# An early-fusion layer on one core: new order tables for every engine, and GpSimd adds eps to the variances in front of its powers

## The chip, the core and the metric

The kernel runs on one core of a Trainium2 chip. The core has five engines that run their own instruction lists in order and wait for one another on semaphores: TensorE (PE in the profile), VectorE (DVE), ScalarE (ACT), GpSimd (POOL) and SyncE (SP), which issues the DMAs. The metric is the device time of one execution in microseconds (us); before the change the median of three runs is 1886.95 us (1885.29 to 1888.73).

## The reference, cut to what matters

There are 8 batch items. Each goes through an attention-free token mixer, is joined with 128 text tokens (256 + 128 = 384 rows of 256 columns), and goes through a Mamba block and a mixture of 8 experts that is applied twice:

```
h = _L0_tok_ref(x, ...)                      # exp(k)*v and exp(k) mixed by exp(w_bias), out_w, residual, layernorm
h = concatenate([h, txt], axis=1)            # 384 rows
h = h + mamba_block(layernorm(h))            # conv of 4 taps, silu, softplus, a scan over 384 steps with 16 states,
                                             # gate, W_out, residual, layernorm (gamma, beta)
h = h + experts(layernorm(h))                # twice: z += sum_e combine_e * w2_e(silu(w1_e(rmsnorm(z))))
```

Every layernorm needs `1 / sqrt(var + eps)`, and the second pass over the experts `1 / sqrt(mean(z*z) + eps)`.

## The kernel before, in words

Three batch items are in flight at a time: the token mixer of item i, the Mamba block of item i - 1 and the experts of item i - 2. The work is cut into named stages, and for each engine a table of stage names, written out by hand as text, fixes the order in which it runs them. `START` holds the run-in of three items, `PERIOD` one item of steady state, and `order(engine)` walks both; `-` and `+` behind a name shift its item. The stages themselves only wait on semaphores, so the tables decide who stands behind whom.

The stages that the prediction speaks of, with the line numbers of the profile before:

- Token mixer: `project`, `mix` (PE, L418), `tok_kv` (DVE, L734), `tok_y` (DVE, L740 to L743: add, reciprocal, multiply), `turn_mixed` (PE, L447, transposes), `mix_out` (PE, L455 and L458), `tok_stats` (DVE, from L749), `pow1` (POOL, L1017), `tok_norm` (DVE, L759 to L769), `pow2` (POOL, L1020), `tok_x2` (DVE, L773), `turn_x2` (PE, L467), `beta` (POOL, L1023).
- Mamba: `widen_x` and `widen_z` (PE), `conv` (DVE, L786), `dbc`, `delta`. Then 16 states: `cast.s` (PE, BC and PICK) puts one row of B into MP, `db.s.0` and `db.s.1` (DVE, L847) multiply it in, `decay.s` (ACT, L660) makes the factor DA, `scan.s.0` and `scan.s.1` (DVE, L857) run the recurrence for two halves of the channels, `c_times.s` and `sum.s` (POOL, L1030 and L1040) multiply by C and add to Y. `finish.0` and `finish.1` (DVE, L866, L868, L870) do the last state and the gate. `mamba_out` (PE, L518, L520), `out_stats` (DVE, L874 to L880), `pow3` (POOL, L1043), `out_norm` (DVE, L887 to L894), `pow4` (POOL, L1046), `z` and `zn.0` (DVE, L912, L902).
- Experts: 16 passes n, each with `up.n.0`, `up.n.1` (PE, HP, 12 matmuls each), `silu.n.0` to `silu.n.3` (ACT, L678), `down.n.0` to `down.n.2` (PE, YP, 4 matmuls each) and `add.n.0` to `add.n.2` (DVE, L981). Between passes 7 and 8: `square` (ACT, L684), `ms` (DVE, L897), `pow_z` (POOL, L1050), `zn.1` (DVE, L906), `turn_z.1` (PE, L531), `low.1` (DVE, L917), `logits`, `shift.1`, `weigh.1` (DVE, small operations).

HP has two slots, YP four. So `up` waits for the `silu` before the last one, and `down` for the `add` of two slots before.

ScalarE's Exp (tok_exp, decay, lg_exp) and Silu (silu, u, sz) lie in different tables; the compiler puts an ACT_TABLE_LOAD wherever the order goes from one to the other.

In front of each power the variance plus eps is made by DVE, and the power, a GpSimd operation, waits for it:

```
v.tensor_scalar(VE1[:, :], MV_T[:, 0:LB, 1], LN_EPS, None, ALU.add).then_inc(var1, 1)      # L751
g.tensor_tensor(RSTD1[:, :], VE1[:, :], HALF[:, 0:LB], ALU.pow).then_inc(rstd1, 1)         # L1017
```

Of the kernel before, what the change touches and what calls it, by code (L numbers as in the profile page):

```python
# [13 lines left out]
P = 128  # L14
# [56 lines left out]
        project.1++ down.5.0 down.5.1 up.6.1 down.5.2 up.7.0 project.2++ cast.6+ down.6.0 up.7.1 down.6.1
        project.3++ cast.7+ down.6.2 down.7.0 mix.0++ cast.8+ down.7.1 down.7.2 mix.1++ turn_mixed++ turn_z.1.0
        turn_z.1.1 turn_z.1.2 cast.9+ mix_out++ up.8.0 logits.1 up.8.1 cast.10+ up.9.0 down.8.0 up.9.1 down.8.1
        down.8.2 up.10.0 down.9.0 up.10.1 turn_x2.0++ up.11.0 cast.11+ turn_x2.1++ down.9.1 down.9.2 cast.12+
        down.10.0 up.11.1 cast.13+ up.12.0 down.10.1 down.10.2 cast.14+ down.11.0 down.11.1 up.12.1 down.11.2
# [1054 lines left out]
```

## Time and profile before

| | |
|---|---|
| median of 3 runs | 1886.95 us (1885.29 to 1888.73) |
| the profiled execution | 1886.55 us, of which the span shown in the trace is 1884.7 us |
| busy: PE, DVE, ACT, POOL | 1581.5, 1386.7, 1006.1, 907.5 us |
| mean granted clock of TensorE | 0.926 of 2.4 GHz |

The table is read so: no engine is busy all the time, and PE is the nearest to it. In steady state the program repeats itself every 212 us, once for each item, so a wait that comes once in this period comes six times in the run (items 1 to 6), and the ends of the run are to be looked at by themselves.

### The profile page before, as it was taken

How to read it: one execution, taken by the hardware profiler on the slowest of the kernel's cores; microseconds unless marked ns; L12 is line 12 of the kernel's file. 1: busy time of each engine (PE TensorE's matmuls, PEld its weight loads, DVE VectorE, ACT ScalarE, POOL GpSimd, SP SyncE). 2: the span in 40 equal slices, each digit the busy share in tenths (PEclk: the TensorE clock that was granted, in tenths of full speed). 3: DMA queues.
4: the chain of work that ended last, by engine and by line, in shares of the span. 5: the costliest groups of instructions: out<-in, count | busy, mean ns of one | idle time of the engine just before them, and what ended most of it. 6: DMA issues, size and time to landing. Idle time of an engine off the chain costs nothing. (4 is left out here: it accounts for less than half of the span.)

```text
span 1884.7 us, 21962 instructions
## 1 busy us (share of the span) xinstructions
PE 1581.5 (84%) x7792; PEld 1122.7 (60%) x7792; DVE 1386.7 (74%) x2137; ACT 1006.1 (53%) x1613; POOL 907.5 (48%) x309
## 2 busy tenths in 40 slices
PE   4533289889988999889988999889997899799989
PEld 2212157656665666656665666656665666567766
DVE  4497968987689867997689867997689867884121
ACT  0672259643875367643875367643874367542221
POOL 0478707770286507770286507771286507870000
PEclk8665689989998999999998999999998999899999
DMA  8201000100000000100000000000000000000000
GB/s 302 66 21 27 17 10 22 30 17 10 18 26 22 13 19 21 30 18 10 18 26 22 13 18 22 27 20 10 18 23 18 14 18 21 23 17 9 1 1 9
DMA packets 28424, 49.30 MB, mean 26 GB/s; under 512 B 3722, under 2 KB 24716, under 8 KB 28060
## 3 DMA queue, kind: packets, MB, share of 16 engines
q1 hardware_dynamic: 28316, 47.91, 8.3%
q8 instruction: 62, 1.02, 0.2%
q14 instruction: 46, 0.38, 0.1%
HBM read 44.36 MB, written 3.54 MB: 25 GB/s over the span
## 5 line engine op out<-in xcount | busy, mean ns | idle before, releaser
L418 PE MATMUL YP<-W,HH 128*128 128x256 f32 x3072 | 709.9, 380 | 3.9 <-DVE Z L981 3.9
L1030 POOL TENSOR_TENSOR ST<-ST,CB 128x1536 f32<-128x1536 f32 x120 | 413.3, 3445 | 472.1 <-DVE ST L857 472.0
L418 PEld LDWEIGHTS YP<-W,HH 128*128 128x128 f32 x3072 | 576.0, 190 | 104.8 <-ACT HH L678 12.7
L418 PE MATMUL HP<-ZNT,W 128*128 128x384 f16 x3072 | 556.1, 333 | 24.8 <-ACT HH L678 18.9
L857 DVE TENSOR_TENSOR_SCAN ST<-DA,MP 128x768 f32<-128x768 f32 x256 | 448.6, 1752 | 23.8 <-ACT DA L660 4.1
L678 ACT ACTIVATE HH<-HP,UNSCALE 128x384 f32<-128x384 f32 x512 | 283.4, 579 | 326.0 <-PE HP L418 221.8
L418 PEld LDWEIGHTS HP<-ZNT,W 128*128 128x128 f16 x3072 | 301.5, 100 | 241.9 <-ACT HH L678 32.7
L1040 POOL TENSOR_TENSOR U<-U,ST 128x1536 f32<-128x1536 f32 x120 | 412.7, 3439 | 9.4
L660 ACT ACTIVATE DA<-DEL,CHAN 128x383 f32<-128x383 f32 x512 | 271.8, 602 | 95.6 <-DVE ST L857 94.9
L847 DVE TENSOR_TENSOR MP<-DU,MP 128x768 f32<-128x768 f32 x256 | 245.7, 960 | 93.8 <-PE MP L418 80.4
L981 DVE SCALAR_TENSOR_TENSOR Z<-YP,COMB,Z 128x256 f32<-128x256 f32 x384 | 166.0, 476 | 142.4 <-PE YP L418 140.0
L678 ACT ACT_TABLE_LOAD x92 | 118.0, 1283 | 39.0 <-PE YP L418 37.8
L418 PE MATMUL MP<-X2T,WIN 128*128 128x384 f32 x256 | 102.9, 534 | 27.9 <-DVE ST L786 13.4
L418 PE MATMUL MP<-BC,PICK 128*128 128x384 bf16 x128 | 46.8, 366 | 81.0 <-DVE MP L847 80.3
L613 ACT ACTIVATE ST<-MP,CHAN 128x384 f32<-128x384 f32 x32 | 21.5, 671 | 129.4 <-PE MP L418 125.1
L418 PEld LDWEIGHTS MP<-X2T,WIN 128*128 128x128 f32 x256 | 50.3, 206 | 62.6 <-issue 30.8
L1043 POOL TENSOR_TENSOR RSTD<-VE,HALF 128x3 f32<-128x3 f32 x8 | 6.9, 862 | 149.9 <-DVE VE L879 149.9
L418 PEld LDWEIGHTS MP<-BC,PICK 128*128 128x128 bf16 x128 | 13.2, 103 | 109.0 <-DVE MP L847 103.7
L660 ACT ACT_TABLE_LOAD x59 | 75.7, 1283 | 1.1
L786 DVE SCALAR_TENSOR_TENSOR ST<-MP,CHAN,ST 128x383 f32<-128x383 f32 (+2 forms) x96 | 58.7, 614 | 14.5 <-ACT ST L613 12.2
L467 PE MATMUL MP<-IDENT,EK 128*128 128x128 f32 x48 | 11.6, 369 | 50.6 <-DVE EK L773 49.7
L518 PE MATMUL MP<-WOUT,SZ 128*128 128x256 f32 x192 | 47.4, 391 | 7.2 <-DVE SZ L870 7.2
(153 smaller groups left out, 1262.1 us busy)
## 6 DMA issues: line engine op xcount, KB each, us to landing
CB<-rows_c SPq DMA_DIRECT2D x128, 192.0 KB, 3.0
HH<-in_w SPq DMA_DIRECT2D x16, 512.0 KB, 4.5
W<-in_w SPq DMA_DIRECT2D x1, 4096.0 KB, 17.4
out_h<-Z SPq DMA_DIRECT2D x8, 384.0 KB, 2.6
X<-in_x SPq DMA_DIRECT2D x8, 256.0 KB, 3.7
WIN<-in_w_in SPq DMA_DIRECT2D x1, 1024.0 KB
H<-in_txt SPq DMA_DIRECT2D x8, 128.0 KB, 2.0
ROW<-in_rows SPq DMA_DIRECT2D x1, 512.0 KB
```

Source lines behind the costliest of these rows:

```text
L418: return nc.tensor.matmul(out_, lhsT, rhs, start=(k == 0), stop=(k == n - 1))
L467: mm = nc.tensor.transpose(MP[:, 3, tb * P:(tb + 1) * P], X2[:, tb, kb * P:(kb + 1) * P], IDENT[:, :])
L518: nc.tensor.matmul(mamba_out(tb), SZ[:, m, own], WOUT[:, m, :], start=(m == 0), stop=False)
L613: a.activation(CONV[:, m, :], MP[:, WIDE[m], 0:T], ACT.Identity, bias=CHAN[:, m, C_CONVB:C_CONVB + 1], scale=CHAN[:, m, TAPS - 1:TAPS]).th ...
L660: ins = a.activation(DA[:, n % DAS, m, 1:], DEL[:, m, 1:], ACT.Exp, scale=CHAN[:, m, C_A + s:C_A + s + 1])
L678: a.activation(HH[:, n % 2, fb, :], HP[:, fb % 2, 0:T], ACT.Silu, scale=UNSCALE[:, 0:1]).then_inc(silued, 1)
L786: ins = v.scalar_tensor_tensor(out=CONV[:, m, j:], in0=xin[:, 0:T - j], scalar=CHAN[:, m, TAPS - 1 - j:TAPS - j], in1=CONV[:, m, j:], op0= ...
L847: v.tensor_tensor(DB.rearrange("p (m t) -> p m t", m=HM), DU[:, own, :], MP[:, 2, 0:T].unsqueeze(1).to_broadcast([P, HM, T]), ALU.mult).th ...
L857: v.tensor_tensor_scan(wide(ST[:, s % RING, own, :]), wide(DA[:, n % DAS, own, :]), DB, 0.0, ALU.mult, ALU.add).then_inc(scanned, 1)
L981: v.scalar_tensor_tensor(out=z[:, tb, :], in0=y_out(c), scalar=COMB[:, n // E, tb, n % E:n % E + 1], in1=z[:, tb, :], op0=ALU.mult, op1=AL ...
L1030: g.tensor_tensor(ST[:, s % RING], ST[:, s % RING], CB[:, n % CBS, :].unsqueeze(1).to_broadcast([P, M, T]), ALU.mult).then_inc(hc_made, 1)
L1040: g.tensor_tensor(Y[:, :, :], Y[:, :, :], ST[:, s % RING], ALU.add).then_inc(y_summed, 1)
```

## The change

The tables of all engines are replaced. The sets of stages are the same, but for `ms`, which is gone from DVE. DVE no longer adds eps to the variances (five small operations an item, L751, L769, L879, L893, L894) nor makes the mean square (L897). The aggregates signal GpSimd directly, and GpSimd does these six operations itself in front of its powers, with a new constant tile EPS, and waits on its own semaphore between the two. The lines of the changed kernel stand a few numbers off from those of the kernel before. Cut to its core:

```diff
-        up.0.1 up.1.0 down.0.0 up.1.1 down.0.1 up.2.0 down.0.2 widen_z.1+ down.1.0 up.2.1 widen_z.2+ up.3.0
+        up.0.1 up.1.0 down.0.0 up.1.1 down.0.1 up.2.0 down.0.2 down.1.0 up.2.1 down.1.1 up.3.0 widen_z.1+
...
-            def aggregate(mv, stat, blocks):
+            def aggregate(mv, stat, blocks, var):
 
                 dve.wait_ge(v_chain, links[0])
                 for tb in range(blocks):
-                    step(v.bn_aggr(mv[:, tb, :], stat[:, tb, :]))
-                dve.wait_ge(v_chain, links[0])
+                    v.bn_aggr(mv[:, tb, :], stat[:, tb, :]).then_inc(var, 1)
...
+            v.memset(EPS[:, :], LN_EPS).then_inc(set_up, 1)
...
-                    aggregate(MV_T, STAT_T, LB)
-                    v.tensor_scalar(VE1[:, :], MV_T[:, 0:LB, 1], LN_EPS, None, ALU.add).then_inc(var1, 1)
+                    aggregate(MV_T, STAT_T, LB, var1)
...
-                    aggregate(MV_B[:, 1], STAT_B, TB)
-                    step(v.tensor_scalar(VE4[:, 0, :], MV_B[:, 1, :, 1], 1.0 + RMS_EPS, LN_EPS * RMS_EPS, ALU.mult, ALU.add))
-                    v.tensor_scalar(VE4[:, 1, :], MV_B[:, 1, :, 1], LN_EPS, None, ALU.add).then_inc(var4, 1)
-                elif stage == "ms":
-                    dve.wait_ge(squared, TB * (i + 1))
-                    v.tensor_scalar(SSE[:, :], SS[:, :], 1.0 / D, RMS_EPS, ALU.mult, ALU.add).then_inc(ms_made, 1)
+                    aggregate(MV_B[:, 1], STAT_B, TB, var4)
...
                 if stage == "pow1":
-                    pool.wait_ge(var1, i + 1)
+                    pool.wait_ge(var1, LB * (i + 1))
+                    g.tensor_tensor(VE1[:, :], MV_T[:, 0:LB, 1], EPS[:, 0:LB], ALU.add).then_inc(eps1, 1)
+                    pool.wait_ge(eps1, i + 1)
                     g.tensor_tensor(RSTD1[:, :], VE1[:, :], HALF[:, 0:LB], ALU.pow).then_inc(rstd1, 1)
...
                 elif stage == "pow4":
-                    pool.wait_ge(var4, i + 1)
+                    pool.wait_ge(var4, TB * (i + 1))
+                    g.tensor_scalar(VE4[:, 0, :], MV_B[:, 1, :, 1], 1.0 + RMS_EPS, LN_EPS * RMS_EPS, ALU.mult, ALU.add)\
+                        .then_inc(q_from, 1)
+                    g.tensor_tensor(VE4[:, 1, :], MV_B[:, 1, :, 1], EPS[:, :], ALU.add).then_inc(eps4, 1)
+                    pool.wait_ge(q_from, i + 1)
+                    pool.wait_ge(eps4, i + 1)
...
                 elif stage == "pow_z":
-                    pool.wait_ge(ms_made, i + 1)
+                    pool.wait_ge(squared, TB * (i + 1))
+                    g.tensor_scalar(SSE[:, :], SS[:, :], 1.0 / D, RMS_EPS, ALU.mult, ALU.add).then_inc(rms_from, 1)
+                    pool.wait_ge(rms_from, i + 1)
```

Three places in the order of the steady state. On DVE, in the token mixer of an item, from the end of `tok_y.0` (L743, in the changed kernel L741) on; L847 is db, L857 scan, L981 add, L897 ms, L906 zn.1. Before:

```order
L743 TENSOR_TENSOR SG<-SG,MP 128x256
L847 TENSOR_TENSOR MP<-DU,MP 128x768
L981 SCALAR_TENSOR_TENSOR Z<-YP,COMB,Z 128x256 x2
L857 SCALAR_TENSOR_TENSOR ST<-DA,MP 128x768
L897 TENSOR_SCALAR SSE<-SS 128x3
L740 SCALAR_TENSOR_TENSOR SG<-SG,MP 128x256
```

And after the change, where L844 is db, L972 add and L738 the begin of `tok_y.1`:

```order
L741 TENSOR_TENSOR SG<-SG,MP 128x256
L972 SCALAR_TENSOR_TENSOR Z<-YP,COMB,Z 128x256 x2
L844 TENSOR_TENSOR MP<-DU,MP 128x768
L738 SCALAR_TENSOR_TENSOR SG<-SG,MP 128x256
L740 RECIPROCAL SG<-SG 128x256
```

The scan and `ms` are gone from between `tok_y.0` and `tok_y.1`; the scan now stands ahead of `tok_y.0`, and the db that is left is that of the other half of the state.

On PE, the stretch from `turn_z.1` to the first `turn_x2` (L467, in the changed kernel L465) and a little on; HP is up, YP from W is down, MP from BC is cast. Before:

```order
L418 MATMUL HP<-ZNT,W 128x384 x12
L418 MATMUL YP<-W,HH 128x256 x8
L418 MATMUL HP<-ZNT,W 128x384 x12
L418 MATMUL YP<-W,HH 128x256 x4
L418 MATMUL HP<-ZNT,W 128x384 x12
L467 MATMUL MP<-IDENT,EK 128x128 x3
L418 MATMUL HP<-ZNT,W 128x384 x12
L418 MATMUL MP<-BC,PICK 128x384
L467 MATMUL MP<-IDENT,EK 128x128 x3
L418 MATMUL YP<-W,HH 128x256 x8
```

And after the change:

```order
L416 MATMUL HP<-ZNT,W 128x384 x12
L416 MATMUL YP<-W,HH 128x256 x12
L416 MATMUL HP<-ZNT,W 128x384 x12
L416 MATMUL YP<-W,HH 128x256 x4
L465 MATMUL MP<-IDENT,EK 128x128 x3
L416 MATMUL MP<-BC,PICK 128x384
L416 MATMUL HP<-ZNT,W 128x384 x12
L465 MATMUL MP<-IDENT,EK 128x128 x3
L416 MATMUL YP<-W,HH 128x256 x4
```

One more `down` (`down.9.1`, four matmuls) stands ahead of the first `turn_x2`, and the cast behind it comes ahead of the `up`.

On ACT, the stretch from the exponential of the first routing (`lg_exp.0`, PR) to the first decays of an item; L678 is silu, L645 sz, L660 decay (each x4). Before:

```order
L671 ACTIVATE PR<-LG 128x36
L660 ACTIVATE DA<-DEL,CHAN 128x383 x4
L678 ACT_TABLE_LOAD
L678 ACTIVATE HH<-HP,UNSCALE 128x384 x4
L645 ACTIVATE SZ<-MP 128x384
L660 ACT_TABLE_LOAD
L660 ACTIVATE DA<-DEL,CHAN 128x383 x8
```

And after the change, in numbers of lines two lower:

```order
L669 ACTIVATE PR<-LG 128x36
L676 ACT_TABLE_LOAD
L676 ACTIVATE HH<-HP,UNSCALE 128x384 x2
L643 ACTIVATE SZ<-MP 128x384
L658 ACT_TABLE_LOAD
L658 ACTIVATE DA<-DEL,CHAN 128x383 x4
L676 ACT_TABLE_LOAD
L676 ACTIVATE HH<-HP,UNSCALE 128x384 x2
```

Each pair of silus now stands between two decays, with a table load ahead of each. From `lg_exp.0` to `tok_exp.3` there are 16 loads before and 22 after, and 8 decays before and 9 after.

## Rows read from the trace of the kernel before

Columns of a window: start:end, length, then busy time and (instructions) of PE, PE's weight loads, DVE, ACT and POOL, then the granted clock (share of 2.4 GHz), the DMA share and GB/s. Columns of a timeline: start, duration, engine, line, operation, out<-in, shape, how many in a row, and in brackets the idle time before and what ended it. Of a row that stands for several instructions, the duration is that of all of them.

**Rows 1.** Windows: run-in, one period, the stretch after the last period

```profile
0.00:244.60 244.60, 101.33 (x239) 55.17 (x240) 167.37 (x204) 93.04 (x156) 127.59 (x50) 0.65 0.24 83
657.50:869.60 212.10, 191.49 (x976) 137.76 (x975) 172.02 (x264) 125.50 (x200) 111.33 (x37) 0.98 0.07 20
1508.00:1884.70 376.70, 342.80 (x1797) 251.59 (x1795) 192.69 (x361) 160.73 (x261) 111.85 (x37) 0.97 0.04 12
```

**Rows 2.** PE's waits in 657.5:869.6: in total, times, longest

```profile
PE MP L447 <- DVE SG L743: 5.1, 1, 5.1
PE MP L467 <- DVE EK L773: 4.6, 1, 4.6
```

**Rows 3.** Windows: the period in three parts

```profile
648.99:766.93 117.94, 113.10 (x577) 82.27 (x577) 83.19 (x140) 82.09 (x127) 47.87 (x16) 1.00 0.06 18
768.65:811.56 42.91, 32.27 (x180) 23.59 (x178) 41.44 (x74) 19.77 (x36) 25.66 (x11) 0.92 0.09 24
811.56:861.09 49.53, 44.40 (x216) 31.24 (x217) 45.65 (x50) 23.20 (x37) 36.08 (x11) 0.97 0.06 17
```

**Rows 4.** Timeline of DVE around tok_y and tok_stats

```profile
772.47 0.95 DVE L847 TENSOR_TENSOR MP<-DU,MP 128x768 f32<-128x768 f32 x1
774.12 1.74 DVE L857 TENSOR_TENSOR_SCAN ST<-DA,MP 128x768 f32<-128x768 f32 x1
775.78 1.27 DVE L897 TENSOR_SCALAR SSE<-SS 128x3 f32<-128x3 f32 x1
788.02 2.16 DVE L751 TENSOR_SCALAR VE<-MV_T 128x2 f32<-128x2 f32 x1
```

**Rows 5.** Timeline of POOL: first and last operation of five states

```profile
814.90 3.45 POOL L1030 TENSOR_TENSOR ST<-ST,CB 128x1536 f32<-128x1536 f32 x1 [1.49 <-DVE ST L857]
846.12 3.43 POOL L1040 TENSOR_TENSOR U<-U,ST 128x1536 f32<-128x1536 f32 x1
```

**Rows 6.** Groups by line: busy, mean ns, idle before

```profile
L870 DVE TENSOR_TENSOR SZ<-U,SZ 128x768 f32<-128x768 f32 x16 | 15.3, 958 | 0.6
L1023 POOL TENSOR_TENSOR H<-H,ROW 128x768 f32<-128x768 f32 x8 | 14.5, 1815 | 48.0 <-DVE EK L773 48.0
L1043 POOL TENSOR_TENSOR RSTD<-VE,HALF 128x3 f32<-128x3 f32 x8 | 6.9, 862 | 149.9 <-DVE VE L879 149.9
L660 ACT ACTIVATE DA<-DEL,CHAN 128x383 f32<-128x383 f32 x512 | 271.8, 602 | 95.6 <-DVE ST L857 94.9
```

**Rows 7.** Windows: the granted clock behind the two long waits

```profile
777.55:784.35 6.80, 4.59 (x18) 4.21 (x18) 6.56 (x9) 2.60 (x5) 3.40 (x3) 0.50 0.07 19
811.67:815.07 3.40, 3.40 (x12) 1.86 (x13) 3.15 (x4) 1.99 (x3) 1.91 (x2) 0.50 0.00 0
```

**Rows 8.** Timelines of DVE and PE around mamba_out

```profile
857.73 1.91 DVE L786 SCALAR_TENSOR_TENSOR ST<-MP,CHAN,ST 128x383 f32<-128x383 f32 x3
859.55 0.87 DVE L981 SCALAR_TENSOR_TENSOR Z<-YP,COMB,Z 128x256 f32<-128x256 f32 x2
863.46 0.43 DVE L874 BATCH_NORM_STATS2 STAT_B<-MP 128x6 f32<-128x256 f32 x1 [1.22 <-PE MP L520]
864.14 0.48 DVE L880 SCALAR_TENSOR_TENSOR ZN<-MP,MV_B,ROW 128x256 f32<-128x256 f32 x1
...
854.32 1.53 PE L418 MATMUL MP<-X2T,WIN 128*128 128x384 f32 x4 [1.81 <-DVE ST L786]
861.09 1.89 PE L518 MATMUL MP<-WOUT,SZ 128*128 128x256 f32 x8
863.26 1.89 PE L518 MATMUL MP<-WOUT,SZ 128*128 128x256 f32 x8
```

**Rows 9.** Window lg_exp.0 to tok_exp.3, and ScalarE at its first load

```profile
698.11:764.95 66.84, 62.62 (x316) 45.50 (x315) 51.13 (x76) 54.15 (x86) 43.79 (x13) 1.00 0.07 19
...
700.37 1.28 ACT L678 ACT_TABLE_LOAD   x1
701.66 1.05 ACT L678 ACTIVATE HH<-HP,UNSCALE 128x384 f32<-128x384 f32 x2
```

More of the change, by code:

```diff
@@ L71 @@
[L71 to L75, printed above, removed]
@@ L102 @@
+        silu.1.2+ silu.1.3+ y_init++ lg_exp.0+ silu.2.0+ silu.2.1+ sz.0++ decay.0++ silu.2.2+ silu.2.3+ sz.1++
     """,
@@ L111 @@
-        scan.12.0 tok_x2+ db.12.1 scan.12.1 db.13.0 scan.13.0 db.13.1 scan.13.1 db.14.0 scan.14.0 db.14.1
-        scan.14.1 db.15.0 scan.15.0 db.15.1 scan.15.1 conv.0+ conv.1+ conv.2+ finish.0 finish.1 conv.3+
-        out_stats.0 out_stats.1 out_stats.2 out_norm bc+ xb.0+ z zn.0.0 zn.0.1 zn.0.2 xb.1+ xb.2+ low.0 xb.3+
-        ope+ shift.0 del+ db.0.0+ weigh.0 add.0.0 add.0.1 add.0.2 add.1.0 scan.0.0+ db.0.1+ scan.0.1+ add.1.1
-        add.1.2 db.1.0+ scan.1.0+ db.1.1+ scan.1.1+ add.2.0 add.2.1 db.2.0+ scan.2.0+ add.2.2 add.3.0 db.2.1+
@@ new lines @@
+        db.7.1 scan.7.1 tok_y.0+ db.8.0 scan.8.0 tok_y.1+ db.8.1 scan.8.1 db.9.0 scan.9.0 tok_stats+ db.9.1
+        scan.9.1 db.10.0 scan.10.0 db.10.1 scan.10.1 db.11.0 scan.11.0 tok_norm+ db.11.1 scan.11.1 tok_x2+
+        db.12.0 scan.12.0 db.12.1 scan.12.1 db.13.0 scan.13.0 db.13.1 scan.13.1 db.14.0 scan.14.0 db.14.1
+        scan.14.1 db.15.0 scan.15.0 db.15.1 scan.15.1 conv.0+ conv.1+ finish.0 finish.1 conv.2+ conv.3+
+        out_stats.0 out_stats.1 out_stats.2 out_norm bc+ xb.0+ zn.0.0 zn.0.1 zn.0.2 z xb.1+ low.0 xb.2+ xb.3+
@@ new lines @@
+        tok_kv.3++ add.6.2 add.7.0 db.8.0+ tok_y.0++ scan.8.0+ add.7.1 add.7.2 tok_y.1++ zn.1.0 zn.1.1 zn.1.2
+        db.8.1+ scan.8.1+ low.1 db.9.0+ scan.9.0+ tok_stats++ shift.1 db.9.1+ scan.9.1+ tok_norm++ db.10.0+
+        weigh.1 add.8.0 add.8.1 scan.10.0+ add.8.2 add.9.0 db.10.1+ tok_x2++ scan.10.1+ db.11.0+ scan.11.0+
+        db.11.1+ scan.11.1+ add.9.1 add.9.2 db.12.0+ scan.12.0+ db.12.1+ add.10.0 add.10.1 scan.12.1+ db.13.0+
+        scan.13.0+ add.10.2 add.11.0 db.13.1+ scan.13.1+ db.14.0+ scan.14.0+ db.14.1+ add.11.1 add.11.2
@@ L130 @@
+        scan.14.1+ db.15.0+ scan.15.0+ add.12.0 add.12.1 db.15.1+ scan.15.1+ finish.0+ finish.1+ add.12.2
+        conv.0++ conv.1++ out_stats.0+ add.13.0 out_stats.1+ out_stats.2+ out_norm+ conv.2++ zn.0.0+ zn.0.1+
+        zn.0.2+ z+ conv.3++ low.0+ add.13.1 add.13.2 bc++ add.14.0 add.14.1 xb.0++ xb.1++ xb.2++ xb.3++ add.14.2
+        add.15.0 ope++ add.15.1 add.15.2 del++ shift.0+ weigh.0+ add.0.0+ add.0.1+ add.0.2+ add.1.0+ db.0.0++
+        scan.0.0++ db.0.1++ scan.0.1++
     """,
@@ new lines @@
+        add.6.1-- tok_kv.2 scan.7.1- tok_kv.3 db.8.0- add.6.2-- add.7.0-- scan.8.0- tok_y.0 add.7.1-- add.7.2--
+        db.8.1- tok_y.1 zn.1.0-- zn.1.1-- zn.1.2-- scan.8.1- db.9.0- low.1-- scan.9.0- tok_stats shift.1--
+        db.9.1- scan.9.1- tok_norm db.10.0- scan.10.0- weigh.1-- add.8.0-- add.8.1-- add.8.2-- add.9.0-- tok_x2
+        db.10.1- scan.10.1- db.11.0- scan.11.0- db.11.1- scan.11.1- add.9.1-- add.9.2-- db.12.0- scan.12.0-
+        db.12.1- add.10.0-- add.10.1-- scan.12.1- db.13.0- scan.13.0- add.10.2-- add.11.0-- db.13.1- scan.13.1-
@@ new lines @@
+        db.14.0- scan.14.0- db.14.1- add.11.1-- add.11.2-- scan.14.1- db.15.0- scan.15.0- add.12.0-- add.12.1--
+        db.15.1- scan.15.1- finish.0- finish.1- add.12.2-- conv.0 conv.1 out_stats.0- add.13.0-- out_stats.1-
+        out_stats.2- out_norm- conv.2 zn.0.0- zn.0.1- zn.0.2- z- conv.3 low.0- add.13.1-- add.13.2-- bc
+        add.14.0-- add.14.1-- xb.0 xb.1 xb.2 xb.3 add.14.2-- add.15.0-- ope add.15.1-- add.15.2-- del shift.0-
+        weigh.0- add.0.0- add.0.1- add.0.2- add.1.0- db.0.0 scan.0.0 db.0.1 scan.0.1
@@ L197 @@
+        c_times.10- sum.10- c_times.11- sum.11- c_times.12- sum.12- c_times.13- sum.13- c_times.14- sum.14-
+        pow3- pow4- c_times.0
     """,
```

191 lines of the change are left out of this document (87 added, 104 removed).

## The prediction

> **What bounds the kernel now.** I read the windows first, since the totals mix stages with different limits. The run falls into a run-in to 244.6 us, six periods of one item to 1508.0, and the end [rows 1]. The six periods hold 1263.4 of 1884.7 us; the one that I take apart, 657.5 to 869.6, lasts 212.1 us, and PE is busy for 191.49 of it [rows 1]. So PE is the engine to look at, and a change that leaves PE's work as it is can win at most the 20.6 us that PE stands, plus what the throttle takes.
>
> Then I read PE's waits in that period. Two lead: 5.1 us before `turn_mixed` until DVE has made `tok_y.1`, and 4.6 us before `turn_x2` until DVE has made `tok_x2` [rows 2]. Behind both, the granted clock is 0.50, which is the lower level of 1.2 GHz: for 4.59 us of PE's work behind the first and 3.40 us behind the second [rows 7]. Half of that, 2.3 and 1.7 us, would not have been spent at 2.4 GHz.
>
> Then I cut the period at three points of PE's own order, to see who is full in each part [rows 3]. The reader is to see three different limits:
>
> - Part a, from the end of `mix.0` to `turn_x2`, 42.91 us: DVE is busy for 41.44, PE for 32.27. DVE is the bound.
> - Part b, from there to `mamba_out`, 49.53 us: PE is busy for 44.40 and DVE for 45.65. GpSimd runs five states without a pause, from 814.90 to 846.12 + 3.43 = 849.55 [rows 5], and the last states need its sum. Three engines are close together.
> - Part c, from `mamba_out` to `mix.0` of the next item, 117.94 us: PE is busy for 113.10. It is the bound, with ScalarE behind it: from `lg_exp.0` to `tok_exp.3`, 66.84 us long, ScalarE is busy for 54.15 and PE for 62.62 [rows 9].
>
> `mix.0` itself takes the 1.72 us between the windows of parts c and a.
>
> **The change, part by part.** Part a. Four things leave DVE's chain between `mix.0` and `tok_x2`: a db of 0.95 us, a scan of 1.74, `ms` of 1.27, and the first eps operation, 2.16 from its start at 788.02 [rows 4]. The db and the scan are moved, not removed: one scan goes ahead of `tok_y.0`, where I count it as hidden, because in part c DVE is busy for only 83.19 of 117.94 us [rows 3]; if `tok_kv` has DVE held up there, its 1.74 us come back. Two more adds, 0.87 us [rows 8], come in ahead of `tok_x2`. That makes 0.95 + 1.74 + 1.27 + 2.16 - 0.87 = 5.2 us less. The two long small operations are long because they run beside a GpSimd operation; another DVE operation with two inputs from SBUF, that of `shift.1` or of `tok_norm`, can now meet the same sum on GpSimd. I add 0.9 for this and for PE's `mix.1`, between nothing and the 2.2 us of the blocked one. So part a becomes 42.9 - 5.2 + 0.9 = 38.6 us. PE has one more `down` in it, and still fits.
>
> Part b. The convolutions of the next item, 1.91 us each [rows 8], and a pair of adds no longer stand between `finish.0`, `finish.1` and the end. What is left is GpSimd's chain: from `turn_x2` to the first of the five states some 2.9 us (a db and a scan, 0.95 + 1.74 [rows 4], and the gaps), 849.55 - 814.90 = 34.65 us for five states [rows 5], and six operations of 0.96 for the two finishes [rows 6], 5.8. Together 43.3 us. PE's own work falls, since `down.9.1` goes to part a and `widen_x.2` to part c, by about 1.5 us each (the row of `widen` [rows 8]; a `down` has four matmuls as well), to about 41 us, and so fits under it. What it costs if the chain is not the end: 49.5 - 3.0 = 46.5 us, where PE's own waits stay.
>
> Part c. It takes over `widen_x.2`, 1.5 us. Two new waits come. PE's third `mamba_out` step needs a buffer that `out_stats.0` frees, and DVE now does one add and two convolutions first: 0.4 + 3.8, and 864.14 + 0.48 - 863.46 = 1.2 for the statistics, 5.4 us against PE's two steps of 2.17 [rows 8]. That is 1.0 us of waiting. And `turn_z.0` has a shorter cover, while the three eps operations of `pow3` and `pow4` now stand on GpSimd in its chain. No row shows such an operation. GpSimd's adds cost 1.82 us for 768 columns [rows 6] and 3.43 for 1536 [rows 5], which leaves 0.2 for none; a power over three columns costs 0.86 [rows 6]. I take 0.3 each, near the small end, as an add of three columns is no power; the range runs from 0.2 to 0.86 each. Less the removed DVE operations, and with `zn.0` now ahead of `z`, I take 1.0 us of waiting at `turn_z.0`, between nothing and 2.6. What queues behind GpSimd's new waits is small: behind `pow1` a `c_times`, behind `pow4` the first `c_times` of the next item; the work that waits is `tok_norm`, `out_norm` and `zn`.
>
> ScalarE decides the rest of part c. In its stretch 22 table loads stand where there were 16, and nine decays where there were eight. A load starts at 700.37 and the next activation at 701.66, so it costs 1.29 us [rows 9]; a decay is four of 0.602 [rows 6]. So ScalarE has 54.15 + 6 x 1.29 + 4 x 0.602 = 64.3 us to do, against PE's 62.62. If ScalarE idles for 2.5 us, the stretch stays at 66.84. It idled for 12.7 before, when it had less to do; the silus now come in twos, so PE's two slots of HP come free more evenly. I take no change. Bounds: 2.5 us shorter with no idle time, 10.2 longer with all of it. Part c is then 117.9 + 1.5 + 1.0 + 1.0 = 121.4 us.
>
> The Trainium skill speaks against this edit: its page "ScalarE: Activation LUTs", section "What ACT_TABLE_LOAD costs", gives about 1283 ns for a load and another 1380 ns to drain, 2.66 us a switch; by it six more loads would cost an estimated 16 us and not 7.7. The trace agrees with the 1283 ns and disagrees with the rest, since the next activation starts 1.29 us behind the load's start [rows 9].
>
> The sum: 38.6 + 43.3 + 121.4 + 1.7 = 205.0 us. I add 1.7 us for one stretch at the low clock that stays, since both long waits get shorter but part a still makes PE wait. That is 206.7, or 5.4 us less than 212.1, and 33 us for six periods. Run-in and end hold parts of the same edits without a full period around them; I take 3 us for both, between a gain of 14 and a loss of 5, as they have eight items' worth of finishes and eps operations but few of the waits at `tok_y`. The profiled execution took 1886.55 us, 0.4 below the median: 1886.55 - 36 = **1851 us**.
>
> **The rivals.** Everything fits: ScalarE has no idle time in its stretch (2.5 us less) and the clock stays high (1.7 less), so a period takes 202.4 us, 9.7 less, and the run about 1825. For it speaks that PE's work per period is only 191.5; against it that ScalarE would have to be full for 64 us with buffers two deep.
>
> Only the removed operations count: `ms` and the first eps operation, 1.27 + 2.16 = 3.4 us a period, give 20 us, and the reordering comes out even, because part b stays at its 46.5 us and part c takes back what it moves: 1867. For it speaks that in part b three engines are within 5 us of one another.
>
> ScalarE takes over, the slower side: if it still idles for 12.7 us in its stretch, the stretch takes 77.0 us, the period 10.2 more than my sum, 216.9, and the run about 1912. It decides from 8 us of idle time on, where the 5.4 are used up. For it speaks that `decay` waits for DVE's scans and `silu` for PE, so some idle time is not its own; against it that a fuller engine waits less. A load that costs more than the 1.29 us that the rows show would end here as well: at twice that, six loads add 7.7 us more a period, and the run would be near 1897. Since a load of 1.29 us is what the rows show, I give this 1 in 100 of the chance below. The Trainium skill's 2.66 us for a switch (the page and section above) would be this case.
>
> Nothing moves: what is saved in part a is waited for in part c, and the time is 1883 to 1890.
>
> **How the numbers follow.** Chances: the forecast 0.48, with a range of its own of 1838 to 1862 (one microsecond a period at `turn_z.0`, one in part a); everything fits 0.13; only the removed operations 0.22; ScalarE takes over 0.12; nothing moves 0.05. A measurement of this kernel can tell about 0.2% from no change, 3.8 us. Of the ScalarE case a small part ends within that, of "nothing moves" nearly all: faster 0.82, same 0.06, slower 0.12. The range goes from 1822, a little under "everything fits", to 1886, where the ScalarE case begins; outside it I leave half of the first and most of the last, under 2 in 10.
>
> **What would show it.** In the changed trace the wait at `turn_mixed` should be near 2 us and part a near 39; the last `finish` should end about 6 us behind GpSimd's last sum, with PE waiting for it or just there; `mamba_out`'s third step should wait 1 us for `out_stats`; GpSimd's small operations should take about 0.3 us; ScalarE's stretch should last 67 us with under 4 us idle, a load still 1.29 us. If PE's waits for `silu` grow past 7 us a period, or part b stays above 46, the forecast is wrong.

## The result, and the profile after

The changed kernel takes 1823.28 us (median of 4 runs, 1821.73 to 1824.35) against 1887.84 before: a ratio of 0.966, with an interval of 0.9643 to 0.9676. That is 64.6 us less where 36 were forecast; the time lies in the range of 1822 to 1886 by 1.3 us, below the forecast's own 1838 to 1862 (chance 0.48), and at the number of the rival "everything fits" (1825 us, chance 0.13). The page of the changed kernel, busy time of the engines with shares of the span:

```profile
PE 1574.9 (87%) x7792; PEld 1119.5 (62%) x7792; DVE 1367.4 (75%) x2090; ACT 1041.7 (57%) x1643; POOL 915.4 (50%) x357
```

PE has the same instructions as before and is busy for 1574.9 us; what fell is the time around them. I cut both runs at the start of the `mamba_out` of each item; of PE's work in the steady state the change moves only `widen_x.2`, four matmuls, across that point. Windows of the kernel before, run-in, six periods, and the last two stretches (start:end, length, then busy time and instructions of PE, PE's weight loads, DVE, ACT and POOL, the granted clock, the DMA share, GB/s):

```profile
0.00:233.79 233.79, 90.52 (x197) 46.31 (x197) 162.29 (x191) 89.99 (x151) 126.73 (x49) 0.64 0.26 87
233.79:1499.44 1265.65, 1139.62 (x5752) 817.56 (x5753) 1027.22 (x1575) 753.91 (x1198) 668.05 (x222) 0.96 0.07 19
1499.44:1696.17 196.73, 175.83 (x906) 125.79 (x904) 152.31 (x227) 115.50 (x182) 107.87 (x34) 0.97 0.06 19
1696.17:1884.70 188.53, 175.53 (x940) 133.03 (x940) 44.88 (x147) 46.73 (x82) 4.84 (x4) 0.98 0.02 5
```

And of the changed kernel:

```profile
0.00:228.66 228.66, 90.85 (x197) 46.74 (x197) 163.55 (x185) 90.24 (x151) 127.30 (x53) 0.70 0.26 89
228.66:1432.91 1204.25, 1127.58 (x5748) 810.65 (x5748) 1006.86 (x1533) 782.66 (x1222) 674.00 (x258) 0.98 0.07 20
1432.91:1626.28 193.37, 176.92 (x909) 126.58 (x909) 152.56 (x232) 122.03 (x188) 108.52 (x38) 0.96 0.07 19
1626.28:1819.70 193.42, 179.58 (x940) 135.49 (x940) 44.47 (x143) 46.77 (x82) 5.61 (x8) 0.96 0.01 5
```

The run-in gives 5.1 us, the six periods 1265.65 - 1204.25 = 61.4, the next stretch 3.4, and the end takes 4.9 back. So the change is one of the steady state. Windows of the changed kernel for parts c, a and b of one item, as [rows 3] has them of before, then part a of the next item, and the stretch from `lg_exp.0` to `tok_exp.3`, as [rows 9] has it:

```profile
621.50:739.83 118.33, 114.61 (x582) 83.23 (x583) 90.06 (x148) 88.13 (x132) 51.63 (x20) 1.00 0.07 20
741.71:781.58 39.87, 32.94 (x186) 23.63 (x186) 38.10 (x72) 19.16 (x34) 24.10 (x14) 0.97 0.09 25
781.58:823.38 41.80, 39.93 (x204) 28.49 (x203) 39.69 (x38) 22.58 (x36) 34.78 (x11) 0.99 0.06 20
943.59:987.60 44.01, 38.35 (x187) 27.41 (x186) 37.69 (x72) 19.16 (x34) 24.14 (x14) 0.84 0.09 23
673.47:738.59 65.12, 62.91 (x320) 46.16 (x319) 54.79 (x78) 63.30 (x96) 47.62 (x14) 1.00 0.08 22
```

Part c is 118.3 us (117.9 before), part a 39.9 (42.9 in [rows 3]), part b 41.8 (49.5). Part a is cut here at the end of `mix.0`, 0.16 us later than in [rows 3]; by this cut it was 42.75. And the point between a and b, `turn_x2`, is one that the change does move, so a and b are best read together: 81.7 to 81.8 us in four of the five full periods, where the item of [rows 3] has 92.3. In one of the five, the one at 943.59, part a takes 44.0 with a mean granted clock of 0.84. ScalarE's stretch is now 65.1 us long with ScalarE busy for 63.3 of it, against 54.15 of 66.84 before. PE's waits in that period (engine, what for, us in total, times, longest):

```profile
PE YP L416 <- DVE Z L972: 3.8, 1, 3.8
PE MP L445 <- DVE SG L741: 2.7, 1, 2.7
PE HP L416 <- ACT HH L676: 2.4, 5, 1.0
PE MP L516 <- DVE SZ L867: 1.3, 1, 1.3
PE MP L529 <- DVE ZN L893: 0.9, 1, 0.9
PE MP L516 <- DVE ZN L876: 0.6, 1, 0.6
```

The wait for `tok_y.1` is 2.7 us, where it was 5.1, and the wait for `tok_x2` [rows 2] is gone; in its place PE waits 3.8 us for an add that stands behind `weigh.1`. The 1.3 us for SZ is the end of the finishes, at `mamba_out`, and so the end of part b. Timelines of DVE and PE just before `turn_x2` (781.58), `tok_x2` and the two `down` ahead of it:

```profile
779.17 1.05 DVE L770 TENSOR_SCALAR EK<-H,MV_T,RSTD 128x256 f32<-128x256 f32 x3
778.62 3.17 PE L416 MATMUL YP<-W,HH 128*128 128x256 f32 x8 [3.82 <-DVE Z L972]
```

`tok_x2` ends at 780.22, and `turn_x2` begins 1.4 us later, when the two `down` (`down.9.0` and `down.9.1`) are through. Timeline of POOL in the same period, GpSimd's new small operations, and the last sum:

```profile
759.48 0.23 POOL L1008 TENSOR_TENSOR VE<-MV_T,EPS 128x2 f32<-128x2 f32 x1
783.02 3.45 POOL L1025 TENSOR_TENSOR ST<-ST,CB 128x1536 f32<-128x1536 f32 x1 [0.91 <-DVE ST L854]
814.23 3.43 POOL L1035 TENSOR_TENSOR U<-U,ST 128x1536 f32<-128x1536 f32 x1
831.76 0.19 POOL L1038 TENSOR_TENSOR VE<-MV_B,EPS 128x3 f32<-128x3 f32 x1 [14.10 <-DVE MV_B L872]
```

They take 0.19 to 0.23 us, which no row of before could say. From the first of the five states, 783.02, to the end of the last sum at 814.23 + 3.43 = 817.66 are 34.64 us, as in [rows 5].

### The profile page after: what moved, and what is told of

It is laid out like the page before. It is cut to its first block and busy times, and to the rows that moved or that the text cites. A ratio compares the mean times of both kernels' runs of the same rounds, so it can differ in the third digit from the quotient of the medians.

```text
span 1819.7 us, 22007 instructions
## 1 busy us (share of the span) xinstructions
PE 1574.9 (87%) x7792; PEld 1119.5 (62%) x7792; DVE 1367.4 (75%) x2090; ACT 1041.7 (57%) x1643; POOL 915.4 (50%) x357
## 5 line engine op out<-in xcount | busy, mean ns | idle before, releaser
L416 PE MATMUL HP<-ZNT,W 128*128 128x384 f16 x3072 | 548.5, 330 | 22.0 <-ACT HH L676 16.4
L416 PEld LDWEIGHTS HP<-ZNT,W 128*128 128x128 f16 x3072 | 296.5, 99 | 248.3 <-ACT HH L676 45.1
L972 DVE SCALAR_TENSOR_TENSOR Z<-YP,COMB,Z 128x256 f32<-128x256 f32 x384 | 166.2, 475 | 153.4 <-PE YP L416 150.7
L844 DVE TENSOR_TENSOR MP<-DU,MP 128x768 f32<-128x768 f32 x256 | 245.3, 958 | 46.0 <-PE MP L416 32.6
L516 PEld LDWEIGHTS MP<-WOUT,SZ 128*128 128x128 f32 x192 | 36.4, 200 | 27.1 <-DVE SZ L867 18.2
```

The costliest lines, as they stand in the source:

```text
L416: return nc.tensor.matmul(out_, lhsT, rhs, start=(k == 0), stop=(k == n - 1))
L516: nc.tensor.matmul(mamba_out(tb), SZ[:, m, own], WOUT[:, m, :], start=(m == 0), stop=False)
L844: v.tensor_tensor(DB.rearrange("p (m t) -> p m t", m=HM), DU[:, own, :], MP[:, 2, 0:T].unsqueeze(1).to_broadcast([P, HM, T]), ALU.mult).th ...
L972: v.scalar_tensor_tensor(out=z[:, tb, :], in0=y_out(c), scalar=COMB[:, n // E, tb, n % E:n % E + 1], in1=z[:, tb, :], op0=ALU.mult, op1=AL ...
```

## The experiments

All times are medians of 4 runs, 5 in the last pair, beside runs of the kernel before on the same chip (1886.5 to 1888.1 us).

**The small operations alone.** The tables of before without `ms`, everything else as changed.

```diff
 START, PERIOD of before
-        db.8.0- ... scan.8.0- ms-- tok_y.1
+        db.8.0- ... scan.8.0- tok_y.1
```

> The order tables of before without ms, GpSimd doing the six small operations. Theory A (the two parts add up, and the tables are most of it): only what VectorE loses counts, ms 1.27 and the first eps operation 2.16 of its chain in part a, up to 3.4 us a period, so 1865 to 1880 us and part a near 39.5. Theory B (the eps edit does the work, since VectorE no longer stands blocked beside GpSimd): 1825 to 1845. Theory C (the eps operations on GpSimd cost as much as they save): 1885 to 1890.

Measured 1864.79 us, ratio 0.9876 (0.9859 to 0.9893): 21.9 us. Windows of one part a, the part b behind it, and the next part c:

```profile
1180.07:1219.13 39.06, 31.24 (x179) 23.01 (x178) 37.78 (x71) 19.60 (x35) 26.08 (x14) 0.96 0.09 26
1219.13:1268.64 49.51, 45.67 (x215) 32.19 (x216) 45.55 (x50) 23.08 (x37) 36.06 (x11) 0.93 0.06 17
1268.64:1386.35 117.71, 113.12 (x578) 82.30 (x577) 82.97 (x137) 82.05 (x127) 48.47 (x19) 1.00 0.06 18
```

Part a is 39.06 us, 3.7 less than before by the same cut; part b is 49.5 to 51.2, not shorter than before; and part c 117.7 to 118.1, so the new operations on the chain behind `mamba_out` cost nothing there. Theory A, 0.2 us under its range.

**The tables alone.** The new tables with the small operations on VectorE, `ms` ahead of `tok_y.1`.

```diff
-        db.8.1- tok_y.1 zn.1.0--
+        db.8.1- ms-- tok_y.1 zn.1.0--
```

> The new tables with the small operations left on VectorE; ms stands ahead of tok_y.1, as it did. Theory A: the changed kernel plus 2 to 3.4 us a period, 1835 to 1845, with parts b and c as short as in the changed kernel. Theory B: 1865 to 1885. Theory C: 1820 to 1825.

Measured 1832.56 us, ratio 0.9712 (0.9697 to 0.9726): 54.1 us. Windows of parts c, a and b:

```profile
835.00:953.21 118.21, 114.60 (x582) 83.22 (x582) 90.30 (x151) 88.13 (x132) 51.41 (x17) 1.00 0.06 19
955.09:996.16 41.07, 33.90 (x186) 24.70 (x186) 38.88 (x74) 19.05 (x34) 22.71 (x11) 0.94 0.09 25
996.16:1038.40 42.24, 40.37 (x205) 28.63 (x203) 40.08 (x38) 22.57 (x36) 35.21 (x11) 0.98 0.07 19
```

Part b is as short as in the changed kernel, and c too: these belong to the tables. Part a is 41.1 to 44.2 in its five periods, and a and b together 83.3 in four of them. Theory A, with 9 us in place of 12 to 22 on top of the changed kernel. The two edits give 22 and 54 us apart and 64 together. DVE of this kernel shows why, with `ms` and the first eps operation in the new order:

```profile
960.23 0.16 DVE L893 TENSOR_SCALAR SSE<-SS 128x3 f32<-128x3 f32 x1
970.98 1.93 DVE L747 TENSOR_SCALAR VE<-MV_T 128x2 f32<-128x2 f32 x1
```

`ms` takes 0.16 us in place of the 1.27 in [rows 4], since GpSimd has nothing to do at that time (its sum ends at 959.03, its next operation starts at 960.48): what the eps edit would have saved there the tables have saved already. And the operation of `shift.1` that takes 1.19 us in the changed kernel takes 0.17 here (974.17); with the eps operation gone it is the one that stands beside the sum. So of the 3.7 us that the eps edit is worth alone, 1.1 go for `ms` and 1.0 for `shift.1`; 1.6 are left on top of the tables, and by 1.6 parts a and b together fall.

**Two convolutions back between the finishes.**

```diff
-        db.15.1- scan.15.1- finish.0- finish.1- add.12.2-- conv.0 conv.1 out_stats.0-
+        db.15.1- scan.15.1- finish.0- conv.0 finish.1- conv.1 add.12.2-- out_stats.0-
```

> The changed kernel with conv.0 and conv.1 put back behind finish.0 and finish.1. Theory A (part b ends with the finishes behind GpSimd's last sum): one convolution of 1.9 us falls between the finishes, part b grows by 1.9 and the wait at the third mamba_out step of 0.6 goes, so 6 x 1.3 to 1.9, 1831 to 1835. Rival (PE's own work is the end of part b, 39.9 of 41.8 us busy): part b grows by 0.6 at most and the time by under 4 us.

Measured 1842.86 us, ratio 0.9755 (0.9733 to 0.9778): 19.6 us back. DVE at the end of part b, from the first finish (L863 to L867) on:

```profile
823.44 2.98 DVE L863 TENSOR_TENSOR ST<-ST,CB 128x768 f32<-128x768 f32 x1
828.32 1.91 DVE L783 SCALAR_TENSOR_TENSOR ST<-MP,CHAN,ST 128x383 f32<-128x383 f32 x3
```

The first product (2.98 us) ends 0.8 us behind GpSimd's last sum (825.61); a convolution of 1.91 us then stands ahead of `finish.1`. Windows of part b of one item, and of parts a and b of the next:

```profile
579.58:623.74 44.16, 40.46 (x205) 28.66 (x203) 41.87 (x42) 22.57 (x36) 35.31 (x11) 0.96 0.07 18
745.92:790.02 44.10, 38.44 (x187) 27.37 (x186) 37.77 (x72) 19.16 (x34) 24.57 (x14) 0.85 0.09 23
790.02:833.14 43.12, 39.41 (x204) 28.06 (x202) 40.94 (x41) 22.57 (x36) 34.28 (x11) 1.00 0.07 19
```

Part b is 44.2 where the changed kernel has 42.3 at that place, and 43.1 to 43.2 in the periods at a low clock, where it has 41.4: 1.8 to 1.9 us, as theory A has it. The rest of the 19.6 is another matter: part a is 44.0 to 44.1 us in four of five periods, at a clock of 0.84 or 0.85, where the changed kernel has that in one, and in the same four part c takes 0.8 to 2.0 more, at a clock of 0.98 or 0.99. The time lies above both expectations for that reason; why the clock falls in so many periods here is not shown.

**The scan back between `tok_y.0` and `tok_y.1`.**

```diff
-        scan.8.0- tok_y.0 add.7.1-- add.7.2-- db.8.1- tok_y.1
+        tok_y.0 add.7.1-- add.7.2-- scan.8.0- db.8.1- tok_y.1
```

> The changed kernel with the scan that was moved ahead of tok_y.0 put back between tok_y.0 and tok_y.1. Theory A (part a follows VectorE's chain): the scan's 1.74 us come back whole in each of six periods, part a 41.5, 1833 us. Rival (VectorE stands ahead of tok_y.0 or at the adds anyway, and the place of the scan is free): 1823, part a unchanged.

Measured 1835.95 us, ratio 0.9725 (0.9711 to 0.974): 12.7 us back. Part a, one at a high clock and one at a low:

```profile
744.50:785.33 40.83, 33.69 (x188) 24.94 (x187) 37.12 (x71) 19.05 (x34) 22.90 (x14) 0.92 0.10 25
948.50:994.61 46.11, 38.97 (x186) 28.46 (x186) 38.60 (x72) 19.04 (x34) 24.12 (x14) 0.81 0.09 22
```

At a high clock it is 40.1 to 40.8, on the mean 1.2 more than the changed kernel's 38.8 to 39.9, and a and b together take 1.4 to 2.1 more; two of five periods are at a low clock, 46.1 and 46.5. So VectorE's chain is the way of part a, and theory A is right in direction; the 12.7 us are the scan and one more period at a low clock.

**A load on ScalarE, after and before.** Six decays of an item make their last quarter twice.

```diff
                         ins = a.activation(DA[:, n % DAS, m, 1:], DEL[:, m, 1:], ACT.Exp, ...)
+                    if 2 <= s < 8:
+                        ins.then_inc(padded, 1)
+                        act.wait_ge(padded, 6 * i + s - 1)
+                        ins = a.activation(DA[:, n % DAS, m, 1:], DEL[:, m, 1:], ACT.Exp, ...)
                     ins.then_inc(da_made, 1)
```

> The changed kernel; in six decays of an item (states 2 to 7) ScalarE makes the last quarter a second time, behind a wait on the first, an estimated 0.6 to 0.8 us each, some 4 us a period, all in the stretch from lg_exp.0 to tok_exp.3. Theory A (ScalarE is full there, 64.8 us with about 1 us idle, and sets the end): part c grows by 3 to 4 us, 1841 to 1847. Rival (PE sets the end, ScalarE's fullness hides behind it): part c within 0.6 us, under 1827.

> The same second quarters in the kernel before. Theory A (there ScalarE idles for 12.7 us of the stretch): part c grows by at most 1 us, 1887 to 1893. Rival (its idle time is all waits that move along): part c grows by 3 to 4 us, 1905 to 1911.

Measured 1847.12 us in the changed kernel, ratio 0.9786 (0.9772 to 0.9801), 23.8 more than without; and 1904.5 in the kernel before, 1.0093 (1.0076 to 1.0109), 18 more. A second quarter takes 0.61 us and 0.64 with what lies around it, 3.8 us a period. Part c of the changed kernel with the load:

```profile
836.28:958.51 122.23, 114.95 (x581) 83.07 (x582) 90.26 (x148) 91.85 (x138) 52.18 (x20) 1.00 0.07 19
```

And of the kernel before with the load:

```profile
870.00:989.56 119.56, 113.18 (x578) 82.20 (x578) 83.15 (x140) 85.37 (x133) 48.34 (x16) 1.00 0.06 18
```

After the change part c grows from 118.33 to 122.23, by 3.9: all of the load, theory A. Before it grows from 117.94 to 119.56, by 1.6 of 3.8, between the two expectations. The time of 1904.5, though, is where the rival had it (from 1905) and far from theory A (up to 1893), because part b also grows, in four of five periods by 0.6 to 1.7, at a granted clock of 0.91 to 0.94 where it had been 0.96 or 0.97 in those periods. So in part c ScalarE had room for more than half of the load before, and has none after; the run as a whole took 3.0 us a period of it before and 4.0 after.

**ScalarE's early silus in fours again.** If ScalarE is what ends part c, taking loads out must shorten it.

```diff
-        decay.1- silu.3.0-- silu.3.1-- sz.2- decay.2- silu.3.2-- silu.3.3-- sz.3- decay.3-
+        decay.1- silu.3.0-- silu.3.1-- sz.2- silu.3.2-- silu.3.3-- sz.3- decay.2- decay.3-
...
-        lg_exp.0- silu.2.0- silu.2.1- sz.0 decay.0 silu.2.2- silu.2.3- sz.1
+        lg_exp.0- silu.2.0- silu.2.1- sz.0 silu.2.2- silu.2.3- sz.1 decay.0
```

> The changed kernel with ScalarE's early silus in fours again (two pairs, then two decays, for states 0 to 3), which takes four table loads, 5.1 us, out of the stretch from lg_exp.0 to tok_exp.3 and makes decays 0 and 2 some 4 us later. Theory A (ScalarE's work as such, 64.3 us in a stretch of 64.8, sets part c): part c falls by 1 to 2 us, down to what PE needs, 1811 to 1818. Rival (the even exchange of two silus and a decay is what keeps PE and VectorE from waiting, loads or no loads): part c grows by 1 to 4 us, 1829 to 1847.

Measured 1826.38 us, ratio 0.9672 (0.9657 to 0.9686), against 0.966 of the changed kernel: no gain. Part c:

```profile
623.49:742.51 119.02, 114.43 (x582) 83.31 (x582) 89.95 (x148) 83.36 (x128) 51.64 (x20) 1.00 0.07 19
```

ScalarE is busy for 4.8 us less and part c is 0.7 longer, which is neither theory's number. Theory A fell: PE, busy for 114.4, stands right behind ScalarE. In the stretch from `lg_exp.0` to `tok_exp.3` ScalarE now waits 6.7 us for PE, where it waited 1.2, and PE waits 1.5 us for a db that a later decay makes late. The edit takes out four loads and makes two decays later at once, so what a load costs by itself in the new order is not shown; fewer of them in this way gave no gain.

**Freeing `tok_norm`, one way.** In the changed kernel one thing in part a still stands: two operations of `tok_norm`, each with two inputs from SBUF, take 7.14 us beside GpSimd, as they did before the change (7.14 at 794.46), and one of `shift.1` 1.19, where 0.17 is usual. Timeline of DVE of the changed kernel:

```profile
758.36 1.19 DVE L919 TENSOR_TENSOR LG<-LG,MX 128x12 f32<-128x12 f32 x1
762.61 7.14 DVE L761 SCALAR_TENSOR_TENSOR H<-H,RSTD,ROW 128x256 f32<-128x256 f32 x2
```

So db.10 and scan.10 go ahead, which take 0.95 and 1.75 us whether GpSimd runs beside them or not.

```diff
-        db.9.1- scan.9.1- tok_norm db.10.0- scan.10.0- weigh.1-- add.8.0-- add.8.1-- add.8.2-- add.9.0-- tok_x2 db.10.1- scan.10.1-
+        db.9.1- scan.9.1- db.10.0- scan.10.0- db.10.1- scan.10.1- tok_norm weigh.1-- add.8.0-- add.8.1-- add.8.2-- add.9.0-- tok_x2
```

> The changed kernel with db.10 and scan.10 of both halves ahead of tok_norm on VectorE, so that the two operations of tok_norm that need two inputs from SBUF come when GpSimd's sum.9 is over and do not stand for 7.1 us. Theory A (part a follows VectorE's chain, and part b GpSimd's chain that starts behind tok_x2): tok_x2 ends 3 to 4 us earlier, GpSimd's five states start 4 us earlier, 18 to 24 us less, about 1802. Rival (PE or ScalarE is what ends a and b by now): 1817 to 1824.

Measured 1814.41 us (1811.12 to 1817.01), ratio 0.9615 (0.9597 to 0.9633): faster than both kernels, though the interval of the changed kernel (0.9643 to 0.9676) is not far. Timeline of DVE, the same two operations:

```profile
970.20 1.24 DVE L760 SCALAR_TENSOR_TENSOR H<-H,RSTD,ROW 128x256 f32<-128x256 f32 x2
```

1.24 us in place of 7.14, with the end of sum.9 (970.77) in their first half. Windows of parts a and b:

```profile
942.96:979.46 36.50, 33.19 (x187) 24.34 (x187) 32.98 (x72) 19.06 (x34) 22.53 (x14) 0.95 0.11 29
979.46:1021.45 41.99, 39.51 (x204) 28.12 (x202) 39.16 (x37) 22.59 (x36) 35.89 (x11) 1.00 0.06 20
```

Part a is 36.3 to 36.5 in three periods and 39.9 and 40.1 in two, at a clock of 0.87. Part b stays at 42.0, since GpSimd's five states behind `tok_x2` take their 34.6 us as before. Theory A in direction; 9 us in place of 18 to 24. The three periods at a high clock are what it has, 198.6 to 198.7 us in place of 201.9; but two of five are at a low clock, and the stretch behind the last period, in which no token mixer runs, takes 199.1 us in place of 193.4, with PE waiting 4.9 us for one add there.

With both this and the silus in fours:

> The kernel with db.10 and scan.10 ahead of tok_norm, and ScalarE's early silus in fours as well. Theory A: both gains add up, 1803 to 1810. Rival: as without the grouping or slower by what the grouping costs, 1814 to 1840.

Measured 1819.74 us, ratio 0.9639 (0.9623 to 0.9655): the rival, the two do not add up.

**Freeing it the other way.** GpSimd does `pow2` ahead of `c_times.9`, and VectorE does `tok_norm`, `weigh.1` and `tok_x2` ahead of `scan.9.1`.

```diff
-        sum.8- pow1 c_times.9- sum.9- pow2 beta
+        sum.8- pow1 pow2 c_times.9- sum.9- beta
...
-        db.9.1- scan.9.1- tok_norm db.10.0- scan.10.0- weigh.1-- add.8.0-- add.8.1-- add.8.2-- add.9.0-- tok_x2
+        db.9.1- tok_norm weigh.1-- tok_x2 scan.9.1- add.8.0-- add.8.1-- db.10.0- scan.10.0- add.8.2-- add.9.0--
```

> The other way to free tok_norm: GpSimd does pow2 ahead of c_times.9, and VectorE does tok_norm, weigh.1 and tok_x2 ahead of scan.9.1, so that GpSimd has nothing to run beside them. Theory A: VectorE waits for lg_exp.1 instead, the adds come 5 us earlier, but GpSimd's c_times.9 starts 9 us later, and its five states only 2 us earlier: 1808 to 1820. Rival (GpSimd's late start costs more than the blocked operations): over 1825.

Measured 1817.87 us, ratio 0.9635 (0.9621 to 0.965), in theory A's range. Part a is 41.2 and part b 40.0, a period 200.2 to 201.5 in place of 201.9, and none of the five full periods has the long stretch at a low clock. Timelines of DVE, the same two operations with GpSimd at rest, and of ACT there:

```profile
959.76 0.86 DVE L760 SCALAR_TENSOR_TENSOR H<-H,RSTD,ROW 128x256 f32<-128x256 f32 x2
972.68 2.13 ACT L657 ACTIVATE DA<-DEL,CHAN 128x383 f32<-128x383 f32 x4 [6.72 <-DVE ST L853]
```

decay.12 stands 6.72 us for `scan.9.1`, which is later now, and the silus behind it with it; PE waits 4.1 us for them. So decay.12 was moved:

```diff
-        lg_exp.1-- decay.12- silu.10.0-- silu.10.1-- silu.10.2-- silu.10.3-- x2t.0 decay.13- x2t.1
+        lg_exp.1-- silu.10.0-- silu.10.1-- silu.10.2-- silu.10.3-- x2t.0 decay.12- x2t.1 decay.13-
```

> The kernel of the other way (pow2 ahead of c_times.9, tok_norm, weigh.1 and tok_x2 ahead of scan.9.1) with decay.12 moved behind silu.10 and the first copy of turn_x2 on ScalarE, since there it stood 6.7 us for scan.9.1 with silu.10 behind it, and PE 4.1 us behind that. Theory A (that wait is what part a lost): part a falls from 41.2 to 37.5 or 38 us, part b stays near 40, 1798 to 1808. Rival (GpSimd's chain, which starts no earlier, takes the wait over at mamba_out): part b grows by what part a loses, 1814 to 1820.

Measured 1828.92 us (1819.75 to 1832.38), ratio 0.9675 (0.9651 to 0.9698). Windows of parts a and b:

```profile
739.72:775.74 36.02, 32.95 (x187) 24.41 (x187) 29.43 (x70) 17.04 (x30) 19.64 (x13) 0.95 0.08 23
775.74:820.72 44.98, 39.59 (x204) 28.08 (x202) 39.40 (x40) 24.62 (x40) 39.62 (x12) 0.99 0.09 23
```

The rival in its mechanism: part a falls by 5.2 us to 36.0, part b grows by 5.0 to 45.0. The time lies above both ranges; part c is 0.7 to 2.1 us longer in three of five periods, and the five runs spread over 12.6 us. GpSimd has 39.6 us of work in part b, its `c_times.9` being part of it, and PE waits at `mamba_out` for the finish behind it. What is won ahead of GpSimd's chain without starting that chain earlier is lost at its end here.

**The changed kernel once more**, beside that one.

> The changed kernel once more, beside the kernel above on the same chip: 1821 to 1825.

Measured 1823.6 us, ratio 0.9657 (0.9644 to 0.9671), with the same parts as the first time, one period at a low clock again.

## Why the prediction was right, and where a size was off

The direction, the three parts and what bounds each were right; the gain came out at 64.6 us for 36. That the time still fell into the range, by 1.3 us, is in part luck: the forecast's own range was missed. An ordinary full period, forecast at 206.7 us, takes 201.9. Of the 4.8 us between them 3.1 lie in part c and 1.7 are the term for the low clock; parts a and b together are right to 0.2 us (81.7 for 38.6 + 43.3). Term by term:

- Part a, forecast 38.6 us: 38.8 to 39.9 in four of five periods. The sum is one of VectorE's chain up to `tok_x2`, and `tok_x2` ends 38.5 us behind `mix.0` (780.22 - 741.71); the rest is `turn_x2`, which now stands behind `down.9.1`. The eps edit alone is worth 3.7 in part a, where the sum had 1.27 + 2.16 = 3.4, but 1.6 on top of the tables, which make `ms` short by themselves. The scan's place is worth 1.2 by experiment (1.74). The allowance of 0.9 for another blocked operation is 1.0: `shift.1`'s 1.19 us. For `tok_norm`, the other operation named there, nothing is new, as it stood beside GpSimd for 7.14 us before as well.
- Part b, forecast 43.3: 41.4 to 43.0. From the end of `tok_x2` to the first state are 783.02 - 780.22 = 2.8 us (2.9), the five states take 34.64 of the 34.65, and the finishes end at 823.3, 5.7 behind the sum (5.8), with PE waiting for them as forecast. The part is shorter than the sum because its cut came later: `turn_x2` no longer comes right behind `tok_x2`, since `down.9.1`, which waits for an add, stands ahead of it on PE. Of what left part b, the experiments test one piece by itself, the convolution between the finishes.
- Part c, forecast 121.4: 118.3. This is the term that was mis-sized, 3.1 us a period. `widen_x.2` is there: PE is busy for 114.6 in place of 113.1. Both new waits exist as named, at the third `mamba_out` step 0.6 us (1.0) and at `turn_z.0` 0.9 (1.0). What the sum left out is that older waits go in exchange: in part c of the kernel before PE waits 1.2 us in the `cast`s for db, 0.7 in `project` for `tok_kv` and 0.5 for u, and in the changed kernel for none of them; with 0.2 less for the silus that is 2.6. And ScalarE's stretch, which I left at 66.84, came down to 65.1, with ScalarE's 63.3 us of work nearly without a pause. The sum of its work (64.3) was close; that a full engine could run so even was the doubt, and put into a rival.
- The eps operations on GpSimd, 0.3 us each: 0.19 to 0.23. On the chain to `turn_z.0` they cost nothing that the experiments show: part c is 118.2 with the small operations on VectorE and 118.3 with them on GpSimd.
- The low clock, 1.7 us a period: a stretch at half clock does stay in every full period, behind `turn_mixed` or behind the add, but an ordinary period has the length of the sum without the term. Where it follows the add it makes `turn_x2` late, and GpSimd's chain, which ends part b, starts from `tok_x2`. Only the period with a longer stretch pays, 3.7 us in parts a and b, about 0.7 a period on the mean.
- Run-in and end, forecast 3 us: 5.1 + 3.4 - 4.9 = 3.6. The loss at the end is real. PE's 940 matmuls take 179.6 us there, at a mean granted clock of 0.96, where they took 175.5 at 0.98, and PE waits 3.5 us for `zn.0` (2.3 before). A wait of 3.5 us for the finishes (0.6 before) ends just where this stretch begins. With no next item there is no `widen` to cover either wait.

The rival "everything fits" has the number, and for most of its reason: ScalarE's stretch is 1.7 us shorter where it had 2.5, with 1.8 us idle, and the low clock costs an ordinary period nothing, though the clock does not stay high as the rival had it. The rival "ScalarE takes over" was wrong, as ScalarE's idle time did not stay at 12.7 us but fell to 1.8. It was right in one point: ScalarE is now full, and each microsecond more on it is one more in part c (3.9 for 3.8). The Trainium skill's 2.66 us for a switch ("ScalarE: Activation LUTs", "What ACT_TABLE_LOAD costs") is not seen here: by that page's figure 22 loads would take an estimated 58.5 us of a stretch of 65.1 that holds nine decays, 2.13 us each, and 24 silus besides.

That two operations of `tok_norm` stand beside GpSimd is what the Trainium skill's "SBUF — State Buffer", "Who interferes with whom", says of a VectorE instruction with two inputs from SBUF. The runs agree: 7.14 us beside `c_times.9` and `sum.9`, 0.86 with GpSimd at rest.

Open: why the clock falls for longer in some periods than in others. Much of what is left of the differences between the experiments goes with it.

## What to carry to other kernels

Cut a period at points that the change doesn't move (`turn_x2` was not one, and only a and b together could be compared), and cost each part by the engine that is full in it; a sum of new waits without the old ones that they replace comes out too pessimistic. Where one engine's chain runs without a pause to the end of a part, as GpSimd's five states do here, time won ahead of it counts only if that chain starts earlier. What an edit is worth by itself can be gone once another has moved its neighbours, as with `ms`. Fewer table loads need not help where another engine is as full and the regrouping makes something late; load the engine on purpose, as in the padded kernels, to see whether it has room left, and look at all parts of the period for what it costs.
